# Cross-attention with a quantised feed-forward part: first tile of the feed-forward part inside attention's last batch, first context split inside the query projections

### What is the reference?

```python
# x (8, 224, 512), ctx (8, 750, 512), 16 heads of 32, feed-forward width 1408
def reference(x, ctx, wq, bq, wk, bk, wv, bv, wo, bo, w_gate, w_up, w_down):
    qh = heads(layernorm(x) @ wq.T + bq)
    kh, vh = heads(ctx @ wk.T + bk), heads(ctx @ wv.T + bv)
    probs = softmax(einsum('bhqd,bhkd->bhqk', qh, kh) / sqrt(32))
    att = merge(einsum('bhqk,bhkd->bhqd', probs, vh))
    x2 = x + att @ wo.T + bo
    y = fp4(layernorm(x2))            # blocks of 16: scale = max|.|/6, eight magnitudes
    gate, up = y @ fp4(w_gate).T, y @ fp4(w_up).T
    return x2 + fp4(silu(gate) * up) @ fp4(w_down).T
```

### What was edited?

What is computed stays the same. The buffers and semaphores that attention and the feed-forward part both use are made once, in a class `Shared`.

- Query projections: the first context is split there, the high part on ScalarE after batch 6, the low part on GpSimd (chunks 0, 2) and on VectorE (chunks 1, 3, after its last batch). The low parts of the key and value weights go from VectorE to GpSimd. The waits for the stores at the block's end go into `attend`, before their first reader.
- Last batch of attention: units 1 to 3 get the pieces "O" (output projection of tile 0) and "Y" (its quantised rows turned). The output weights are split in unit 1, weight groups 0 and 1 (four items each) in units 1 to 3; tile 0's residual, normalisation and quantisation run in units 2 and 3; tile 1's attention rows are loaded, scaled and split at the end of unit 3.
- Feed-forward: the step i = -2 is gone; the block starts with the splits of groups 2 and 3 and the step i = -1.
- Attention's block no longer waits at its end for the stores of the attention rows; the first reader behind it does.

```diff
 # prepare, ScalarE
+                if b == B - 2:
+                    act.wait_ge(first_ctx_loaded, 16)
+                    for c in range(KC):
+                        nc.scalar.activation(ctx_hi[:, c, :], ctx_raw[:, c, :], ACT.Copy
+                                             ).then_inc(ctx_hi_ready, 1)
 # prepare, VectorE
-                if b < 4:
-                    weights_lo(b)
...
+            for c in (1, 3):
+                dve.wait_ge(ctx_hi_ready, c + 1)
+                nc.vector.tensor_tensor(ctx_lo[:, c, :], ctx_raw[:, c, :], ctx_hi[:, c, :].bitcast(F32),
+                                        ALU.subtract).then_inc(ctx_lo_dve, 2)
 # prepare, SyncE
-            sp.wait_ge(item_stored, 16)
-            sp.wait_ge(first_ctx_loaded, 16)
-            sp.wait_ge(q_stored[0], 32 * (B // 2))
-            sp.wait_ge(q_stored[1], 32 * (B // 2 - 1) + 32 * G)
 # unit_plan
     if last and g > 0:
-        pieces = [p for p in pieces if p[0] != "K"]
+        pieces = {1: [("T", 0), ("T", 1)], 2: [("T", 2), ("O", 0), ("T", 3)], 3: [("Y", 0)]}[g]
 # attend, SyncE
             for k in range(2):
-                sp.wait_ge(att_stored[k], 32 * UNITS // 2)
 # attend, GpSimd
-                if last:
-                    scale_att(nc, pool, 0, att_lo, att_r, att_in, r_in, att_scaled)
+                        if last and (g, h) == (G - 1, 0):
+                            quant.values(pool, Y_ITEM, 0, s.y, D)
+                    if last and g == 1:
+                        scale_att(nc, pool, s, 0)
+                        for c in (0, 2):
+                            pool.wait_ge(wo_hi_ready, c + 1)
+                            nc.gpsimd.tensor_tensor(s.wo_lo[:, c, :], s.wo_raw[:, c, :],
+                                                    s.wo_hi[:, c, :].bitcast(F32), ALU.subtract
+                                                    ).then_inc(wo_lo_pool, 1)
+                        pool.wait_ge(s.bo_loaded, 16)
+                        add_bias(nc, pool, s, 0)
+                    elif last and g == 2:
+                        quant.ratios(pool, Y_ITEM, 0, s.y, D)
+                    elif last:
+                        scale_att(nc, pool, s, 1)
+                        add_bias(nc, pool, s, 1)
 # attend, ScalarE
+                        if last and g == 2:
+                            act.wait_ge(s.bv_loaded, 16)
+                            attention_hi(nc, act, s, 0)
...
+                        elif op == "head" and last and g in (1, 2):
+                            if g == 1:
+                                output_weights_hi(at[0])
+                            weight_hi(g - 1, at[0])
+                    if last and g == 2:
+                        act.wait_ge(s.var_ready, 1)
+                        nc.scalar.activation(s.std[:, :], s.mv[:, 1:2], ACT.Sqrt).then_inc(s.std_ready, 1)
+                    elif last and g == G - 1:
+                        attention_hi(nc, act, s, 1)
 # attend, VectorE
+                            elif kind == "O" and quarter == KC - 1:
+                                residual(nc, dve, s, 0, side_banks[side(g, n, last)])
...
+                    elif last and g == 2:
+                        dve.wait_ge(piece_done, piece_number(b, 2, 2, last) + 1)
+                        normalise(nc, dve, s, 0)
+                        dve.wait_ge(s.y_ready, 1)
+                        quant.scales(dve, Y_ITEM, 0, s.y, D)
+                    elif last:
+                        attention_lo(nc, dve, s, 1)
 # attend, TensorE
+                            elif kind == "O":
+                                pe.wait_ge(wo_lo_dve if quarter % 2 else wo_lo_pool, quarter // 2 + 1)
+                                pe.wait_ge(s.att_lo_ready, quarter + 1)
+                                last_mm = split_products(nc, side_banks[bank][:, :], [
+                                    (s.att_hi[:, quarter, :], s.att_lo[:, quarter, :],
+                                     s.wo_hi[:, quarter, :], s.wo_lo[:, quarter, :])],
+                                    start=quarter == 0, stop=quarter == KC - 1)
...
+                            elif kind == "Y":
+                                pe.wait_ge(quant.value_ready, Y_ITEM + 1)
 # feed_forward
-            attention_hi(0)
-            output_weights_hi((2, 3))
-            weights_hi([0])
+            weights_hi(range(2, EARLY_GROUPS))
...
-            for i in range(-2, 2):
+            for i in range(-1, 2):
                 step(i, i % 2)
```

More of the change, by code:

```diff
@@ new lines, in load_att, with add_bias, attention_hi @@
+def load_att(sp, s, att_s, recip_s, rows):
+    sp.dma_start(s.att_lo[:, :, :].bitcast(F32), att_s[:, bass.ds(rows, P)].rearrange(
+        "(c p) q -> p c q", p=P)).then_inc(s.att_in, 16)
+    load_recips(sp, recip_s, s.att_r, rows, s.r_in)
+def add_bias(nc, pool, s, t):
+    pool.wait_ge(s.x_in, t * 16 + 16)
+    nc.gpsimd.tensor_tensor(s.xb[:, :], s.xb[:, :], s.bo[:, :], ALU.add).then_inc(s.xb_ready, 1)
+def attention_hi(nc, act, s, t):
+    act.wait_ge(s.att_scaled, t + 1)
+    for c in range(KC):
+        nc.scalar.activation(s.att_hi[:, c, :], s.att_r[:, c, :], ACT.Identity, bias=s.bv[:, c:c + 1]
+                             ).then_inc(s.att_hi_ready, 1)
@@ new lines, in attention_lo, with residual @@
+def attention_lo(nc, dve, s, t):
+    for c in range(KC):
+        dve.wait_ge(s.att_hi_ready, t * KC + (c + 1))
+        nc.vector.scalar_tensor_tensor(
+            out=s.att_lo[:, c, :], in0=s.att_r[:, c, :], scalar=s.bv[:, c:c + 1],
+            in1=s.att_hi[:, c, :].bitcast(F32), op0=ALU.add, op1=ALU.subtract).then_inc(s.att_lo_ready, 1)
+def residual(nc, dve, s, t, bank):
+    dve.wait_ge(s.o_done, t + 1)
+    dve.wait_ge(s.xb_ready, t + 1)
+    wait(dve, s.x2_stored, t * 16)
+    nc.vector.tensor_tensor(s.x2[:, :], bank[:, :], s.xb[:, :], ALU.add).then_inc(s.x2_ready, 1)
+    dve.wait_ge(s.x2_ready, t + 1)
+    nc.vector.bn_stats(s.st[:, :], s.x2[:, :])
+    dve.drain()
+    nc.vector.bn_aggr(s.mv[:, :], s.st[:, :]).then_inc(s.stats_ready, 1)
+    dve.wait_ge(s.stats_ready, t + 1)
+    nc.vector.tensor_scalar(s.mv[:, 1:2], s.mv[:, 1:2], EPS, None, ALU.add).then_inc(s.var_ready, 1)
@@ L276, in _, with weights_lo @@
             pool.wait_ge(identity_ready, 2)
-            for g in range(G):
+            for g in range(G // 2):
                 for h in range(HG):
                     wait(pool, stack_ready, g * HG + h)
[L280 to L283, removed]
+                    pool.memset(early_kstack[96:STACK, g, h, :].bitcast(F32), 1.0).then_inc(stack_ready, 1)
+            pool.wait_ge(stack_ready, G // 2 * HG)
+            def weights_lo(n):
+                k, c = divmod(n, KC)
+                pool.wait_ge(w_hi_ready, n + 1)
+                nc.gpsimd.tensor_tensor((wk_lo, wv_lo)[k][:, c, :], wraw_kv[:, k, c],
+                                        (wk_hi, wv_hi)[k][:, c, :].bitcast(F32), ALU.subtract)
+            for n in range(KC + 2):
+                weights_lo(n)
+            quant.ratios(pool, 0, 0, item[:, :], 512)
+            for n in range(KC + 2, 2 * KC):
+                weights_lo(n)
+            quant.values(pool, 0, 0, item[:, :], 512)
+            for c in (0, 2):
+                pool.wait_ge(ctx_hi_ready, c + 1)
+                nc.gpsimd.tensor_tensor(ctx_lo[:, c, :], ctx_raw[:, c, :], ctx_hi[:, c, :].bitcast(F32),
+                                        ALU.subtract).then_inc(ctx_lo_ready, 1)
         @block.scalar
@@ L334, in _ @@
                 if b == 3:
-                    quant.magnitudes(act, 0, wt[:, :], 512)
+                    quant.magnitudes(act, 0, item[:, :], 512)
+                if b == B - 2:
+                    act.wait_ge(first_ctx_loaded, 16)
+                    for c in range(KC):
+                        nc.scalar.activation(ctx_hi[:, c, :], ctx_raw[:, c, :], ACT.Copy
+                                             ).then_inc(ctx_hi_ready, 1)
         @block.vector
@@ L580, in piece_number @@
         def piece_number(b, g, n, last):
-            before = sum(len(plans[i, last][1]) for i in range(g))
+            pieces = [kind for i in range(g) for kind, _ in plans[i, last][1]]
+            pieces += [kind for kind, _ in plans[g, last][1][:n]]
+            before = sum(kind not in "OY" for kind in pieces)
             a_batch = sum(len(plans[i, False][1]) for i in range(G))
-            return b * a_batch + (FIRST_PIECES + before + n)
+            return b * a_batch + (FIRST_PIECES + before)
+        Y_ITEM = B * W_BATCH
         def sums_count(b, g, h):
@@ L653, in load_early, with load_late @@
+            def load_late(g):
+                if g == 0:
                     sp.wait_ge(k_split, 2 * UNITS)
                     sp.wait_ge(v_ready, NCH * B)
[L655 to L669, removed]
+                    for k in range(EARLY_GROUPS):
@@ L717, in batch @@
                         store_att((b - 1) * SQ, G - 1, v[g]["att"])
+                    if last:
+                        load_early(g)
```

(81 more changed lines are left out.)

405 lines of the change are left out of this document (201 added, 204 removed).

### What does the profiler show before the change?

One profiled execution on the slowest core, in us unless ns is written; L12 is line 12 of the kernel. 1 busy time (PEld: TensorE's weight loads), 2 busy tenths in 40 slices (PEclk: granted clock), 3 DMA queues, 4 the chain that ended last, 5 costly groups with the idle time before them and its releaser, 6 DMA issues. The chain is left out here.

```text
span 1131.5 us, 21124 instructions
## 1 busy us (share of the span) xinstructions
PE 1045.3 (92%) x7004; PEld 874.3 (77%) x7004; DVE 799.3 (71%) x1215; ACT 515.9 (46%) x964; POOL 550.6 (49%) x452
## 2 busy tenths in 40 slices
PE   5977999999999999999999998387999999999996
PEld 5876888778778787787787866276888888888885
DVE  6946688677787886877878865588666666666643
ACT  3432554654645546546455445544333333333321
POOL 4010765864756658647566567244333333333311
PEclk9988999999999999999999997599999999999998
DMA  8666265364453652634536336610212122111000
GB/s 275 194 181 148 74 180 150 81 168 112 128 159 101 175 152 76 170 112 126 162 100 175 100 96 208 218 56 29 66 57 68 64 65 73 56 56 56 28 19 28
DMA packets 93213, 128.48 MB, mean 114 GB/s; under 512 B 13680, under 2 KB 52976, under 8 KB 93168
## 3 DMA queue, kind: packets, MB, share of 16 engines
q1 hardware_dynamic: 93168, 127.90, 39.2%
HBM read 63.53 MB, written 27.23 MB: 80 GB/s over the span
## 5 line engine op out<-in xcount | busy, mean ns | idle before, releaser
L920 DVE TENSOR_REDUCE mx<-max_banks 112x1 f32<-112x752 f32 x256 | 231.3, 933 | 77.4 <-PE max_banks L1027 77.0
L858 ACT ACTIVATE probs<-score_bank 125x448 f32<-125x448 f32 x384 | 202.9, 541 | 95.9 <-PE score_bank L1048 92.2
L1027 PE MATMUL max_banks<-kstack,qstack 96*112 96x376 f32 x512 | 137.5, 360 | 20.4 <-DVE mx L920 10.8
L1048 PE MATMUL score_bank<-qstack,kstack 98*125 98x224 f32 x768 | 152.3, 287 | 3.0 <-DMA qstack<-mrow 1.4
L1048 PEld LDWEIGHTS score_bank<-qstack,kstack 98*125 98x125 f32 x768 | 131.9, 191 | 22.5 <-ACT probs L858 7.0
L95 PE MATMUL gu_banks<-w_hi,yT_hi 128*128 128x512 f32 (+1 forms) x336 | 126.2, 376 | 2.5 <-DVE raw_buf L1525 2.5
L97 PE MATMUL gu_banks<-w_hi,yT_lo 128*128 128x512 f32 (+1 forms) x336 | 124.7, 371 | 0.0
L769 POOL TENSOR_TENSOR half_sum<-probs 125x448 f32<-125x448 f32 x72 | 83.7, 1162 | 77.3 <-ACT probs L858 77.3
L1027 PEld LDWEIGHTS max_banks<-kstack,qstack 96*112 96x112 f32 x512 | 77.8, 180 | 51.9 <-DVE mx L920 24.4
L147 POOL TENSOR_TENSOR code_h<-raw_buf,ninv_h 128x1408 f32<-128x1408 f32 x14 | 37.8, 2698 | 127.2 <-DVE ninv_h L139 127.2
L95 PE MATMUL side_bank<-ctx_hi,early_w 128*128 128x376 f32 (+1 forms) x256 | 88.4, 345 | 6.9 <-POOL ctx_lo L754 6.8
(11 more groups left out here) (135 smaller groups left out, 2396.7 us busy)
## 6 DMA issues: line engine op xcount, KB each, us to landing
kstack<-kT_hi SPq DMA_DIRECT2D x256, 93.8 KB, 2.2
raw_buf<-ctxT SPq DMA_DIRECT2D x8, 1500.0 KB, 7.0
kstack<-kT_lo SPq DMA_DIRECT2D x128, 93.8 KB, 2.2
qstack<-q_s SPq DMA_DIRECT2D x96, 112.0 KB, 2.3
w_s<-w_T SPq DMA_DIRECT2D x33, 256.0 KB, 2.2
wt<-w_items SPq DMA_DIRECT2D x8, 1024.0 KB, 5.6
early_w<-w_s SPq DMA_DIRECT2D x4, 1024.0 KB, 7.8
late_lo<-w_s SPq DMA_DIRECT2D x5, 768.0 KB, 7.2
```

The lines of the kernel that those rows point to most:

```text
L858: nc.scalar.activation(probs[:, h, 2 * cp * SQ:2 * (cp + 1) * SQ], score_banks[(HALF * h + cp) % 2][0:CH, 0:2 * SQ], ACT.Exp, scale=SCORE_ ...
L920: nc.vector.reduce_max(mx[:, 2 * h + t:2 * h + t + 1], max_banks[0:QT, t, :, 0:KH], AX.XY).then_inc(max_ready, 1)
L1027: last = nc.tensor.matmul(max_banks[0:QT, t, s, 0:KH], qstack[0:96, g, h, t * QT:(t + 1) * QT], kstack[0:96, g, h, k0:k0 + KH], start=True ...
L1048: last = nc.tensor.matmul(score_banks[(HALF * h + cp) % 2][0:CH, k * SQ:(k + 1) * SQ], kstack[0:STACK, g, h, c * CH:(c + 1) * CH], qstack[ ...
```

### How long did it take before?

| | before |
|---|---|
| median of 3 runs | 1132.91 us (1130.27 to 1133.41) |
| the profiled execution: own time, span | 1133.28 us, 1131.5 us |
| TensorE busy | 1045.3 us (92%) |
| TensorE weight loads | 874.3 us (77%) |
| VectorE busy | 799.3 us (71%) |
| ScalarE busy | 515.9 us (46%) |
| GpSimd busy | 550.6 us (49%) |
| mean granted TensorE clock | 0.973 |

### What happened to the run time?

New time over old: 1.015, so slower.

The changed kernel took 1148.85 us (median of 4 runs, 1144.97 to 1156.52) against 1132.05 us before (4 runs, 1130.27 to 1133.41). The ratio is 1.015, 95% interval 1.0117 to 1.0183: slower by 17 us.

What follows compares the result with a forecast made beforehand. At attention's end the kernel was taken to wait for chains, not a full engine, with VectorE pacing the first steps after. 1132.9 - 22 + 6 - 3 = 1114 us, set to 1115 for late weight loads; range 1107 to 1123.

Steps and rivals of the forecast that it cites:

- between them the work is the same: Attention's batches between the first seam and attention's end: work unchanged, so no term for them in the sum.
- the two seams: Where the change acts: the first seam, with the split context, 3 us off; attention's end, 22 us off.
- The gain at attention's end: Tile 1's output projection starts about 2.5 us behind the last copy of attention rows, near 711 us: 20 us earlier.
- The further 2 us: Behind attention's end: one weight split fewer stands in front of the rest, another 2 us off.
- The price in the last batch: Attention's last batch: twelve more TensorE products, two ScalarE table loads, splits and waits that push exponentials; 6 us on.
- strongest way to a slower kernel: Last batch: tile 0's chain stalls in-order queues in three units, some 10 us each; about 1138 us; slower given 0.03.
- The first seam: TensorE idled 6.9 us for the split context; the idle doesn't vanish, but 3 us come off.
- VectorE's two low parts of the first context: First seam: two low parts of 2.26 us stand before the block's end, in place of the wait for stores.

### Why was the prediction wrong?

The prediction was 1115 us, 17 us faster than before; measured were 1148.85 us, 17 us slower.

**The main cause: one instruction of VectorE, in a stretch that was taken as unchanged.** The prediction began with "between them the work is the same", meaning the batches of attention between the two seams, and put their time at no change. That is the step that failed. The work was the same; the time of the six loop batches (batches 1 to 6) grew from 454.5 to 474.8 us. Once a batch VectorE makes one chunk of the next context's low part while GpSimd makes three, and comes for it just as GpSimd begins its third chunk. The trace puts the two starts within 14 ns in all six batches after the change, and within 10 ns in five of six before (95 ns in the other). Before the change GpSimd stood still for VectorE every time; after it VectorE stood still for GpSimd in five of the six: 3.7 us instead of 0.93, a batch 2.6 us longer at full clock, and 3.6 to 5.4 us longer where TensorE's granted clock fell to half as well, 4 to 5 us later and for 3.4 or 6.8 us. Two runs turned this around with one wait each. The kernel before, with VectorE made to come second, took 1144.6 us (ratio 1.0121, VectorE's instruction 2.44 us); the changed kernel, with VectorE made to come first, took 1122.7 us (ratio 0.9924), with batches of 75.1 us and the clock at 1.00 in the whole loop. What turned the tie isn't shown. GpSimd's two chunks ahead of it take 3.58 to 3.60 us instead of 3.54 to 3.56, but 3.58 us also in the one batch that VectorE won, so this length alone doesn't decide. The Trainium skill, in "SBUF — State Buffer", section "Who interferes with whom", says that VectorE and GpSimd take one port pair as a lock and that "Issue order, not op shape, decides who blocks." The traces agree: the same two instructions, 0.93 or 3.7 us by who goes first. By the section "SBUF: two separate sides" of the same page of the Trainium skill, the engine that starts first has the pair "for the whole instruction"; here VectorE waited for two instructions of GpSimd's.

**The gain at attention's end was sized rightly.** Tile 1's output projection was forecast 20 us closer to the last copy of attention rows: 23.4 us became 2.4 us. The further 2 us forecast for a weight split done early show as 1.2 us in the stretch behind it.

**The price in the last batch was the term that was mis-sized: 6 us forecast, 18.6 us measured** (from the last batch's load of weight items to its last copy, 92.4 to 111.0 us). It was put together from added instructions and two table loads, with the shares of busy time as proof of room. Busy shares don't price a wait in an in-order queue. The case that the prediction gave as its strongest way to a slower kernel, chains of loads and reciprocals that stall three units, is what happened here, with units 1 to 3 longer by 9.4, 2.5 and 8.2 us, though it didn't by itself make the kernel slower. In unit 1 ScalarE's exponentials stood 7.0 us behind a copy that waited for the first weight load, and the queue stood 9.2 us behind the reciprocals' store, itself behind 4 MB of weight loads. With the loads moved behind the store the queue's wait for it fell from 9.5 to 2.3 us. In unit 3 GpSimd's two products for tile 0 waited for VectorE's weight splits, 3.1 and 3.0 us instead of 1.06; with the splits moved out the unit fell by 4.2 us. But none of these repairs, each made with VectorE first, got the kernel below the 1122.7 us of that alone: with the copy moved the next wait, of 9.2 us, took its place (1126.1 us), with the splits moved out as well it took 1124.9 us, and with the copy and the loads moved 1124.4 us. So no single one of these waits sets the length of the last batch; which of them together do isn't shown.

**The first seam: 3 us forecast, 2.7 us measured, which is luck.** The weight items for batch 1 were loaded at 157.7 us instead of 160.4, but the first batch had lost the tie as well (3.96 us instead of 1.07). With VectorE first the load came between 151.8 and 155.1 us in five runs, so the seam and the first batch together are worth 5 to 9 us. VectorE's two low parts of the first context, priced at 2.26 us each, took 0.93, with GpSimd done before they began; what the rest comes from isn't shown.

**Not forecast at all:** the steps of the feed-forward loop take 27.31 us instead of 26.98, in all 4.1 us from gate and up of step 1 to the end. Giving the early weights and the raw context their old place didn't change it, the other buffers of these products weren't moved back, and the cause stays open.

With VectorE made to win the tie the kernel is 9 us faster than before, still 8 us short of the forecast; the last batch's price, 12.6 us above its term, is more than that.

### What carries over to other kernels?

Where VectorE and GpSimd both read two operands from SBUF at the same time, look in the trace who comes first, and fix the order by a wait if one of them is on the critical path: a tie that happens to be won can be lost after a change elsewhere, and the loser pays for the instructions of the other. Such a wait is no idle time in the profile: the waiting instruction itself gets longer, so compare the times of one instruction from batch to batch. Before moving a stage into an in-order queue, list what each moved instruction waits for, and what stands in the DMA queue ahead of it; idle shares of the engines say nothing on that. When one such wait is removed, look for the one behind it before counting the gain.

### What did the runs show of the hardware that was not expected?

VectorE's subtraction of 128x750 took 0.93 us when it came first, 2.44 us when it came 0.14 us after GpSimd's instruction had begun, and 3.7 us in the changed kernel where both starts lie within 14 ns: in that case GpSimd got two instructions in before it. The recorded starts don't tell who wins. In the first batch VectorE's start lies 0.24 us ahead of GpSimd's third chunk before the change and 0.22 us ahead after it, and it took 1.07 us before and 3.96 us after. GpSimd pays in the same way when it comes second: in unit 3 of the last batch its products of 128x512 began behind weight splits of VectorE and took 3.0 and 3.1 us instead of 1.06.

A small store behind 4 MB of loads of the same queue held up the queue that waited for it for 9.1 to 9.5 us in five runs, and for 2.3 us with those loads issued after it. The Trainium skill, in "DMA: Bandwidth & Descriptors", section "Two DMAs through the same engine are not ordered", says that descriptors in one queue of one DMA engine start in order; the two times agree with that.
